# Forming the second layernorm's centred row in one step from two centred inputs, with its statistics beside the transposes

**Profile.** The page is one execution under the profiler, slowest core; times in us unless marked ns, Lnnn a source line. Parts: engine busy times, 40 slices in busy tenths (PEclk is TensorE's granted clock), DMA queues, the critical chain, the costliest instruction groups (busy, mean ns, idle before and its releaser), DMA issues.

```text
span 127.5 us, 2119 instructions; the slowest of 8 cores (125.8 to 127.5 us)
## 1 busy us (share of the span) xinstructions
PE 107.5 (84%) x705; PEld 76.4 (60%) x708; DVE 95.8 (75%) x215; ACT 69.9 (55%) x137; POOL 41.8 (33%) x74
## 2 busy tenths in 40 slices
PE   5758978897976889969999999997994999999910
PEld 2128877886964435647655676644551688889800
DVE  5648799967986999999989589995498243737462
ACT  4143678738669996837853388859770122214100
POOL 7731689898595029940000000000003600000020
PEclk9999999999999999999999999999999999999998
DMA  4999999999999999993000000000000000000002
GB/s 125 228 300 294 307 256 219 303 355 347 324 301 316 308 339 379 324 360 135 0 5 0 0 0 5 0 3 0 5 0 0 5 8 0 0 0 0 0 0 82
DMA packets 3788, 17.95 MB, mean 141 GB/s; under 512 B 688, under 2 KB 1344, under 8 KB 2880
## 3 DMA queue, kind: packets, MB, share of 16 engines
q0 software_dynamic: 720, 11.01, 25.9%
q1 hardware_dynamic: 3056, 6.79, 19.4%
HBM read 17.53 MB, written 0.26 MB: 140 GB/s over the span
## 4 chain that ended last, share of the span: by engine, by line
PE 53%; DVE 25%; DMA 8%; issue 6%; ACT 4%; SPq 2%; DVEq 0%; POOL 0%; ACTq 0%
PE bank L958 29%; PE score L958 17%; DMA x_sb<-x 8%; DVE score L796 6%; DVE stats L722 3%; PE score L974 3%; SPq L474 2%; PE bank L1057 2%; DVE xn L753 2%; DVE wq_lo L762 2%; PE bank L974 2%; DVE m_hl L802 2%; DVE looked_dve L813 2%; DVE xT_lo L780 2%; DVE k_st L776 1%
## 5 line engine op out<-in xcount | busy, mean ns | idle before, releaser
L525 POOL TENSOR_TENSOR rstd<-var_eps,expo 128x1 f32<-128x1 f32 x12 | 8.0, 663 | 68.8 <-DVE var_eps L730 68.8
L796 DVE CUSTOM_DVE_ANT_0 score<-score,mask_sb 128x512 f32<-128x512 f32 (+3 forms) x32 | 25.8, 844 | 2.9 <-PE score L958 2.7
L665 ACT ACTIVATE prob<-bank 128x512 f32<-128x512 f32 (+2 forms) x40 | 20.1, 553 | 7.6 <-PE bank L958 7.1
L958 PE MATMUL score<-kT,qT 128*128 128x512 f32 (+1 forms) x48 | 15.6, 406 | 1.4 <-issue 1.1
L958 PE MATMUL bank<-no_data 128*128 128x512 bf16 x42 | 13.8, 447 | 3.0 <-issue 1.6
L958 PE MATMUL bank<-qT,kT 128*128 128x512 f32 (+3 forms) x64 | 14.8, 324 | 0.3 <-ACT qT L657 0.3
L958 PEld LDWEIGHTS bank<-qT,kT 128*128 128x128 f32 x64 | 10.3, 189 | 4.5 <-ACT prob L665 2.3
L974 PE MATMUL bank<-ident_sb,xn 128*128 128x128 f32 x36 | 6.8, 320 | 5.3 <-DVE xn L753 4.4
L958 PEld LDWEIGHTS score<-kT,qT 128*128 128x128 f32 x48 | 7.3, 188 | 4.7 <-issue 3.9
L678 ACT ACTIVATE looked<-w_gu_first 128x1024 bf16<-128x1024 f32 x9 | 9.5, 1058 | 0.2
L974 PEld LDWEIGHTS bank<-ident_sb,xn 128*128 128x128 f32 x36 | 4.6, 161 | 8.2 <-DVE xn L753 6.4
(11 more groups left out here) (140 smaller groups left out, 244.4 us busy)
## 6 DMA issues: line engine op xcount, KB each, us to landing
w_gu_first<-ffn_gu POOLq DMA_DIRECT2D x3, 2048.0 KB, 13.7
w_down<-ffn_down POOLq DMA_DIRECT2D x1, 3584.0 KB, 21.3
x_sb<-x SPq DMA_DIRECT2D x8, 256.0 KB, 9.7
wq_raw<-w_q SPq DMA_DIRECT2D x1, 1024.0 KB, 8.7
wo_raw<-wo SPq DMA_DIRECT2D x1, 1024.0 KB, 15.0
w_gu_last<-ffn_gu POOLq DMA_DIRECT2D x1, 1024.0 KB, 11.7
gate_sc<-gate_scale SPq DMA_DIRECT2D x1, 896.0 KB, 11.4
wkv_raw<-w_kv SPq DMA_DIRECT2D x1, 512.0 KB, 4.7
```

The lines of the kernel that those rows point to most:

```text
L525: nc.gpsimd.tensor_tensor(rstd[:, slot:slot + 1], var_eps[:, slot:slot + 1], expo[:], ALU.pow).then_inc(rstd_ready, 1)
L665: nc.scalar.activation(prob[:, g % CG, PROB_AT[b]:PROB_AT[b + 1]], bank[SHIFTED[turn % 3]][:, ST_FIRST[b]:ST_FIRST[b] + ST_WIDTH[b]], ACT. ...
L796: op = nc.vector.tensor_tensor_reduce(sc, sc, mask_sb[:, S - width:S], 1.0, -3 * BIG, ALU.add, ALU.max, rowmax[:, g, qb:qb + 1])
L958: return nc.tensor.matmul(o, l, r, start=start, stop=stop)
```

**Old kernel.**

| | before |
|---|---|
| time, median of 3 runs | 130.12 us (129.23 to 130.2) |
| span of the profiled execution, slowest core | 127.5 us (cores 125.8 to 127.5) |
| TensorE busy | 107.5 us, 84% |
| VectorE busy | 95.8 us, 75% |
| ScalarE busy | 69.9 us, 55% |
| GpSimd busy | 41.8 us, 33% |
| granted TensorE clock, medians of the two dies | 0.967 and 0.964 |
| chain that ended last, by engine | TensorE 53%, VectorE 25%, DMA 8%, issue 6% |

**Computes.**

```python
def _layernorm(x, axis=-1, eps=1e-05):
    m = jnp.mean(x, axis=axis, keepdims=True)
    v = jnp.var(x, axis=axis, keepdims=True)
    return (x - m) / jnp.sqrt(v + eps)

x = L0_attn_hidden_states                      # (1, 1024, 512)
# causal attention, 32 query heads, 8 key heads, head size 16, rotary positions
x = x + _layernorm(_L0_attn_ref(_layernorm(x), Wq, Wk, Wv, Wo))
# gate/up/down with int32 weights and scales, silu(gate) * up, inner size 1792
x = x + _layernorm(_L0_ffn_ref(_layernorm(x), gate_wq, gate_scale, up_wq, up_scale, down_wq, down_scale))
```

**Change tried.** x is centred early, on GpSimd, behind the split of the output weights. The projection's row is centred on VectorE, from PSUM into y_sb, right behind its statistics. One step then forms x2n = y_sb * rstd + x2 from the two centred rows; its statistics are taken from x2n, and GpSimd adds x's mean back to form x2 for the last residual. The step that formed x2 first, the centring of it, and the GpSimd shift are gone.

```diff
--- before.py
+++ after.py
@@ -151,7 +151,7 @@
     act.insert(act.index(("KE", TT - 3)), ("QE", *QE_ACT[0]))
     act += [("KH", TT - 2)] + [("QE", *at) for at in QE_ACT[1:3]] + [("KH", TT - 1), ("QE", *QE_ACT[3]), ("KE", TT - 2), ("KE", TT - 1)] + [("QE", *at) for at in QE_ACT[4:]]
     dve += [("QE", *QE_DVE[0]), ("KL", TT - 2), ("QE", *QE_DVE[1]), ("KL", TT - 1)]
-    pool += [("LATE",), ("GU", 3), ("DOWN",)] + [("WO_SPLIT", h) for h in range(GQ)]
+    pool += [("LATE",), ("GU", 3), ("DOWN",)] + [("WO_SPLIT", h) for h in range(GQ)] + [("XC",)]
 
 
 
@@ -266,7 +266,6 @@
         var_eps = sb("var_eps", [P, NORMS])
         rstd = sb("rstd", [P, NORMS])
         expo = sb("expo", [P, 1])
-        shift = sb("shift", [P, 2])
         rowmax = sb("rowmax", [P, NKV, QB])
         m_hl = sb("m_hl", [P, NKV, QB, 2], F32R)
         inv_sum = sb("inv_sum", [P, NU, QB, CG])
@@ -375,9 +374,9 @@
         late_ready, shifted_done, shifted_read, pv_done = sem("late_ready"), sem("shifted_done"), sem("shifted_read"), sem("pv_done")
         o_ready, ot_done, inv_ready, atn_ready = sem("o_ready"), sem("ot_done"), sem("inv_ready"), sem("atn_ready")
         ax_done, ahi_ready, alo_ready, wo_done = sem("ax_done"), sem("ahi_ready"), sem("alo_ready"), sem("wo_done")
-        x2_ready, x2n_ready, x2t_done, x2hi_ready, x2lo_ready = (sem("x2_ready"), sem("x2n_ready"), sem("x2t_done"),
+        x2n_ready, x2t_done, x2hi_ready, x2lo_ready = (sem("x2n_ready"), sem("x2t_done"),
                                                                  sem("x2hi_ready"), sem("x2lo_ready"))
-        shift_ready, x2s_ready = sem("shift_ready"), sem("x2s_ready")
+        x_centred, attn_centred, x2s_ready = sem("x_centred"), sem("attn_centred"), sem("x2s_ready")
 
         dve_look_ready, look_ready, most_ready, turned_ready, flag_ready = (
             sem("dve_look_ready"), sem("look_ready"), sem("most_ready"), sem("turned_ready"), sem("flag_ready"))
@@ -585,17 +584,18 @@
                     nc.gpsimd.tensor_copy(wo_hi[:, h], wo_raw[:, h]).then_inc(wo_hi_ready, 1)
                     pool.wait_ge(wo_hi_ready, h + 1)
                     nc.gpsimd.tensor_tensor(wo_lo[:, h], wo_raw[:, h], wo_hi[:, h].bitcast(F32), ALU.subtract).then_inc(wo_lo_ready, 1)
+                elif kind == "XC":
+
+                    pool.wait_ge(xn_ready, OWN_AT + 1)
+                    nc.gpsimd.tensor_scalar(x2[:], x2[:], mv[:, OWN_AT, 0:1], None, ALU.subtract).then_inc(x_centred, 1)
                 elif kind == "Y1":
                     inverse_root(ATT)
-
-                    nc.gpsimd.tensor_scalar(shift[:, 0:1], mv[:, ATT, 0:1], rstd[:, ATT:ATT + 1], -1.0, ALU.mult, ALU.mult).then_inc(shift_ready, 1)
                 elif kind == "X2":
                     inverse_root(RES)
                 elif kind == "XU":
 
                     pool.wait_ge(x2n_ready, 1)
-                    pool.wait_ge(shift_ready, 1)
-                    nc.gpsimd.tensor_scalar(x2[:], x2[:], shift[:, 0:1], None, ALU.add).then_inc(x2s_ready, 1)
+                    nc.gpsimd.tensor_scalar(x2[:], x2n[:], mv[:, OWN_AT, 0:1], None, ALU.add).then_inc(x2s_ready, 1)
             inverse_root(FIN)
 
         @block.scalar
@@ -827,18 +827,20 @@
                 elif kind == "Y1_STATS":
                     dve.wait_ge(wo_done, 1)
                     mean_var(bank[3], ATT)
+                    dve.wait_ge(mean_ready, ATT + 1)
+                    nc.vector.tensor_scalar(y_sb[:], bank[3], mv[:, ATT, 0:1], None, ALU.subtract).then_inc(attn_centred, 1)
                 elif kind == "Y1":
 
                     dve.wait_ge(rstd_ready, ATT + 1)
-                    nc.vector.scalar_tensor_tensor(out=x2[:], in0=bank[3], scalar=rstd[:, ATT:ATT + 1], in1=x2[:], op0=ALU.mult, op1=ALU.add).then_inc(x2_ready, 1)
+                    dve.wait_ge(attn_centred, 1)
+                    dve.wait_ge(x_centred, 1)
+                    nc.vector.scalar_tensor_tensor(out=x2n[:], in0=y_sb[:], scalar=rstd[:, ATT:ATT + 1], in1=x2[:], op0=ALU.mult, op1=ALU.add).then_inc(x2n_ready, 1)
                 elif kind == "X2_STATS":
-                    dve.wait_ge(x2_ready, 1)
-                    statistics(x2[:], RES)
+                    dve.wait_ge(x2n_ready, 1)
+                    statistics(x2n[:], RES)
                 elif kind == "X2":
                     mean(RES)
                     variance(RES)
-                    dve.wait_ge(mean_ready, RES + 1)
-                    nc.vector.tensor_scalar(x2n[:], x2[:], mv[:, RES, 0:1], None, ALU.subtract).then_inc(x2n_ready, 1)
                 elif kind == "XU":
                     dve.wait_ge(x2hi_ready, 1)
                     nc.vector.tensor_tensor(x2T_lo[:].rearrange("p k q -> p (k q)"), bank[1], x2T_hi[:].rearrange("p k q -> p (k q)").bitcast(F32),
```

**Forecast.** The prediction took a serial VectorE chain, whose flag TensorE's branch awaits, to bound the kernel around the change. The sooner row counted nothing and the added subtraction 0.6 us: 130.1 + 0.6 = 130.7 us, range 129.9 to 131.4.

**Outcome.** The edit cost 2.0% of the run time.

The changed kernel took 132.68 us (median of 4 runs, 131.13 to 133.41) against 129.79 us before on the same chip (4 runs, 129.23 to 130.2). The ratio is 1.0203, with a 95% interval of 1.0124 to 1.0282: slower by 2.0%, and clearly so, where 0.5% had been forecast and 131.4 us was the upper end of the range. One of the four runs, the one of 133.41 us, counts as slow because it is over 1.5% above the fastest; the other three have a median of 132.53 us. The profiled execution is the run of 132.82 us itself, and in every run of the changed kernel the time is 1.7 to 1.8 us above the span of its slowest core, so a difference of spans is a difference of times.

The account below looks back on a forecast made before the run.

Parts of the forecast that it names:

- That the flag and not the row x2n sets TensorE's return: At TensorE's branch before the feed-forward part: transposes wait for the flag, so x2n some 0.9 us sooner is worth nothing.
- The size of the added step: On VectorE ahead of the look's reduction: subtracting over the projection's row from PSUM moves the flag by about 0.62 us.
- All behind them moves by 0.6 us: Behind the flag: TensorE's return, the transposes and everything after them come 0.6 us later, giving 130.7 us.
- The way to a faster kernel: At TensorE's return: if its fillers' end sets it, the row's 0.9 us partly shows, 129.6 us; no separate chance given.
- The upper end of the range, 131.4 us: Whole kernel: slowest time in the expected range from 129.9 us; slower by over 1% was given chance 0.11.

**Why the prediction was wrong.**

**That the flag and not the row x2n sets TensorE's return: right.** The prediction held that TensorE waits to branch on the flag that VectorE writes, and not for the centred row x2n, so that a row 0.9 us sooner is worth nothing. In the changed kernel x2n was ready at 97.67 us and the flag at 97.73, and TensorE came back at 99.44. With VectorE's reduction of the look at the weights, which leads to the flag, put ahead of the centring the flag ended 0.40 us sooner and the return came 0.40 us sooner.

**The size of the added step: right.** The new subtraction was put at 0.62 us, the 0.69 us of a step that reads a whole row from PSUM less the overlap with its neighbour. It took 0.74 us, its neighbour started 0.66 us after it, and the flag moved from 2.58 to 3.21 us behind the start of the projection's statistics on every core, 0.63 us. The stages from the first gate step to the last residual step were then the same to 0.01 us.

**"All behind them moves by 0.6 us": this is the step that failed.** The sum took the rest of the kernel as rigid, and the part ahead of the flag as unchanged. Three terms stood at nothing.

The first is the end of VectorE's program. The change has one wait-only instruction more there (257 instructions in the trace instead of 256), because the combined step waits for two more semaphores. With it a fetch of 8,192 bytes of instructions that used to start 3.4 us behind the last residual step, when the kernel was over, starts 1.4 to 1.6 us behind it, while the output is being stored. The last store packets end with the fetch, SyncE waits 2.2 to 3.5 us for them instead of 1.4 to 1.6, and a median core loses 1.0 us. With one idle wait added to VectorE in the kernel before, and nothing else, the time rose from 129.14 to 130.49 us (0.9%, interval 0.6 to 1.2%); with one on GpSimd it did not (129.07 us). With the waits of the change packed into one instruction less, so that the programs were as long as before, the fetch and the store were back where they had been. That is shown. The Trainium skill, page "Runtime: NRT & Kernel Launch", section "Instruction fetch mechanics", says that the cost of crossing a 16 KiB boundary is "one DMA tail-bump, mostly hidden". With the packet of 8,192 bytes that comes at 103 to 106 us this fits as far as the traces go: the stage it falls into took 19.72 us before and after the change. With the one that meets the last store the measurement differs, since the time rose by 1.2 to 1.4 us. Why another 0.5 us passes between the store's last packet and the end of the span (1.28 us instead of 0.76) stays open.

The second is TensorE's clock. While TensorE waits for VectorE it runs fillers, matmuls whose result nobody reads, and between two groups of them it turns (transposes) w_most, the result of the look. The later turn leaves TensorE idle for 0.84 us instead of 0.20, and the 1.4 to 1.7 us ahead of its return follow. In the profiled execution of the changed kernel one core of eight was granted half the clock from 99.3 to 102.7 us, right behind these gaps: 4.52 us instead of 3.42 from the first transpose to the first gate step. The core ended at 131.0 us, the others at 127.6 to 129.8, and the slowest core is the time. With only this gap made in the kernel before (fillers of 208 columns instead of 512) the median rose from 129.2 to 130.22 us, in seven of twelve runs by 1.0 to 1.4 us and in the others hardly. With the gap filled in the changed kernel at its old program lengths (eight fillers instead of five) the median fell from 131.37 to 130.21 us, and the runs from 130.2 to 132.7 us down to 129.8 to 130.4 us. So it is shown that the gap costs time, in some runs and not in others. That it does so by the clock is seen in one trace; in the other runs the spans and mean clocks of single cores fit it. The Trainium skill, page "TensorE: Matmul & The Clock Gate", Part 1, calls the throttled state the default, which activity releases; the half clock behind the idle stretch agrees.

The third is the early centring of x on GpSimd, which the prediction did not price. It takes 1.57 us, and a small subtraction of VectorE that feeds TensorE, beside it at about 55 us, takes 0.62 us instead of 0.16. It took over 0.5 us on 24 of 32 traced cores of kernels with the early centring and on 2 of 32 of kernels without it, and such a core then came to the projection's statistics 0.46 us later than the others. No run leaves out this centring alone, so its price is read from the traces; why the subtraction ends while GpSimd is still at work stays open.

**The main cause** of the measured 2.0% is thus not the moved arithmetic on the way to the flag but what the change set off beside it: the instruction fetch in the store, 0.9% (1.2 to 1.4 us) by itself, and the gap in TensorE's fillers, with the clock lost on single cores, 1.0 us by itself in the kernel before. The kernel after the change was 2.9 us over the one before. With the fetch moved back it was 2.2 us over it, and with the gap filled as well 1.0 us. For that last 1.0 us the traces show the flag's 0.63 us, which had been foreseen, and the 0.46 us beside GpSimd's centring, on six of eight cores. The parts do not add up exactly: a delay on one core is hidden by a slower one, and the intervals are wide.

**The rivals.** The way to a faster kernel, a return of TensorE set by the end of its fillers and not by the flag, was rightly held to be weak: the return followed the flag. The upper end of the range, 131.4 us, had no mechanism behind it; the scatter of eight cores, with the slowest deciding, was not in it.

**What stays open.** With the look's reduction ahead of the centring the flag lost only 0.23 us, and yet the kernel was 1.2 us over the one before. The 0.46 us beside GpSimd's centring makes that 0.7 us, which the interval (0.5 to 1.7 us) holds; TensorE's idle time ahead of its return was also 0.2 us longer there, but no fall of the clock was caught.

**What to carry to other kernels.**

When a step is put on a serial path, look at what the engines beside it do meanwhile: a gap in TensorE's fillers has to be filled again by the same amount, or a single core can lose its clock and take the whole chip's time with it. A step moved to an idle stretch of GpSimd is not free for that: look at what VectorE does beside it, on every core, since the scatter of the cores hides half a microsecond in a table of medians. Count the instructions of each engine's program, waits included, before and after an edit; where the last fetch lies near the last store, one wait-only instruction can be worth more than the arithmetic, and an idle wait added to the old kernel tells whether it is. A row that is ready sooner gains nothing while a branch behind it waits for a flag.

**What the runs showed of the hardware that I had not expected.**

- A fetch of 8,192 bytes that met the store took 0.31 to 0.56 us on six cores of the changed kernel, but 1.31 and 1.62 us on the other two, and the store's last packets ended with it; the time to landing of the second store went from 1.8 to 3.6 us on the core where it took 1.31 us.
- One wait-only instruction on VectorE moved the fetch by 1.9 us and the time by 0.9%; the same on GpSimd did nothing (ratio 0.9988).
- 0.64 us more of idle time on TensorE, off the critical path, cost 1.0 to 1.4 us in seven runs of twelve.
- A VectorE subtraction over 128x4 took 0.62 us beside GpSimd's centring over 128x512, and 0.16 us without it.
- A subtraction over 128x512 took 0.74 us with its source in PSUM and 0.48 us with its source in SBUF.
